# Adaptive feed-forward kernel on 8 cores: one quarter's squares moved to TensorE, one weight chunk widened by ScalarE, new instruction orders

## The diff under test

Quad 2 is taken out of the fourth-power path: its `fourth` on ScalarE and the second accumulating DMA go, and four `squares` calls of quad 2 come to TensorE. Chunk 4 is taken out of `DIRECT`, so its scaling is `scale` on VectorE and `widen` on ScalarE. The two bias products of y stand between `y_product(0)` and `y_product(1)`, `means(4)` stands ahead of `first_product(0, 0)`, the rows' second half is finished and stored in two pieces, and many calls change places in the three engines' lists.

```diff
-DIRECT = {0: 1, 4: 2, 5: 2, 6: 2, 8: 2, 9: 3, 10: 1, 11: 2, 12: 2}
+DIRECT = {0: 1, 5: 2, 6: 2, 8: 2, 9: 3, 10: 1, 11: 2, 12: 2}
...
+    OUTPUTS = [(0, slice(0, T)), (1, slice(0, T // 2)), (1, slice(T // 2, T))]
...
-            for m in range(MT):
-                sp.wait_ge(rows_ready, m + 1)
-                sp.dma_start(out[m * P:(m + 1) * P, :], x_sb[:, m, :]).then_inc(stored, 16)
+            for k, (m, cols) in enumerate(OUTPUTS):
+                sp.wait_ge(rows_ready, k + 1)
+                sp.dma_start(out[m * P:(m + 1) * P, cols], x_sb[:, m, cols]).then_inc(stored, 16)
...
             pool.dma_start(h[:, 0, :, :], h[:, 1, :, :], accum_op=ALU.add).then_inc(added, 16)
-            pool.wait_ge(fourth_ready, 3)
-            pool.wait_ge(added, 16)
-            pool.dma_start(h[:, 0, :, :], h[:, 2, :, :], accum_op=ALU.add).then_inc(added, 16)
...
@@ ScalarE
+            biases()
+            condition(0)
+            condition(1)
             digit(0)
-            digit(1)
             y_high(0)
             y_high(1)
+            digit(1)
             y_low(0)
             y_low(1)
...
             relu(0)
+            widen(4)
+            high(0)
+            digit(6)
             square(0)
-            digit(6)
-            high(0)
             digit(7)
+            relu(1)
             digit(8)
-            relu(1)
             widen(7)
+            high(1)
             square(1)
-            high(1)
             digit(9)
-            fourth(0)
             relu(2)
             widen(9)
             square(2)
             digit(10)
             relu(3)
+            fourth(0)
+            widen(10)
             fourth(1)
+            digit(11)
             square(3)
-            widen(10)
-            digit(11)
-            fourth(2)
-            high(3)
             widen(11)
             digit(12)
+            high(3)
             widen(12)
...
@@ VectorE
+            condition_product(0)
+            condition_sum(0)
+            condition_product(1)
+            condition_sum(1)
+            bias_low()
             absolute(0)
...
             scale_direct(0)
-            scale(1)
             level(2)
             absolute(3)
             difference(2)
+            scale(1)
             level(3)
...
-            scale_direct(4)
+            absolute(7)
+            scale(4)
             level(6)
-            absolute(7)
+            absolute(8)
             difference(6)
-            absolute(8)
...
             scale_direct(11)
+            fold(0)
+            scale(12)
+            fold(1)
             low(3)
-            scale(12)
-            fold(0)
-            fold(1)
             scale_direct(12)
...
-            for m in range(MT):
+            for m, cols in OUTPUTS:
                 dve.wait_ge(acc_full, m + 1)
-                nc.vector.scalar_tensor_tensor(out=x_sb[:, m, :], in0=acc_ps[:, m, :], scalar=rinv[:, m:m + 1],
-                                               in1=x_sb[:, m, :], op0=ALU.mult, op1=ALU.add).then_inc(rows_ready, 1)
+                nc.vector.scalar_tensor_tensor(out=x_sb[:, m, cols], in0=acc_ps[:, m, cols], scalar=rinv[:, m:m + 1],
+                                               in1=x_sb[:, m, cols], op0=ALU.mult, op1=ALU.add
+                                               ).then_inc(rows_ready, 1)
...
@@ TensorE
-            idle(14)
-            y_product(0)
-            pe.wait_ge(dve_consts, 8)
+            idle(13)
+            y_product(0, 0)
+            y_product(0, 1)
             means(0)
-            y_product(1)
-            means(1)
...
             y_bias(0)
             y_bias(1)
-            idle(2)
+            means(1)
+            y_product(1, 0)
+            y_product(1, 1)
+            idle(1)
             means(2)
-            idle(1)
             y_remainder(0)
             y_remainder(1)
-            idle(2)
+            idle(1)
             means(3)
+            idle(5)
+            means(4)
             first_product(0, 0)
-            means(4)
             first_product(1, 0)
-            idle(1)
             means(5)
...
             first_product(8, 0)
+            first_product(8, 1)
             means(11)
-            first_product(8, 1)
             projection(9, 0)
+            squares(2, 2, first=True)
+            squares(2, 1)
+            squares(2, 0)
             projection(9, 1)
             projection(9, 2)
+            means(12)
             projection(9, 3)
-            means(12)
-            squares(3, 0, first=True)
-            squares(3, 1)
+            squares(2, 3)
             projection(10, 0)
             projection(10, 1)
             projection(10, 2)
+            projection(10, 3)
+            squares(3, 1)
+            squares(3, 0)
             squares(3, 3)
-            squares(3, 2)
-            projection(10, 3)
             projection(11, 0)
             projection(11, 1)
             projection(11, 2)
             projection(11, 3)
-            fourths(last=True)
+            fourths()
+            squares(3, 2, last=True)
             last_projection(12)
```

More of the change, by code:

```diff
@@ L268, in _ @@
                 sp.dma_start(x_sb[:, m, :], x_tiles[:, m, :]).then_inc(x_in[m], 16)
-            for m in range(MT):
-                sp.wait_ge(rows_ready, m + 1)
-                sp.dma_start(out[m * P:(m + 1) * P, :], x_sb[:, m, :]).then_inc(stored, 16)
-            sp.wait_ge(stored, 16 * MT)
+            for k, (m, cols) in enumerate(OUTPUTS):
+                sp.wait_ge(rows_ready, k + 1)
+                sp.dma_start(out[m * P:(m + 1) * P, cols], x_sb[:, m, cols]).then_inc(stored, 16)
+            sp.wait_ge(stored, 16 * len(OUTPUTS))
         @block.gpsimd
@@ L351, in _, with biases, condition @@
             act.wait_ge(small_in, 16)
[L352 to L359, removed]
-            for m in range(MT):
+            def biases():
+                act.wait_ge(onehot8_ready, 1)
+                for b in range(B):
+                    nc.scalar.activation(bias_rhs[:, b, :], small_sb[0:N_SUBJ, S_SIDE:S_COND].bitcast(F32), ACT.Copy,
+                                         scale=onehot8[:, b:b + 1]).then_inc(bias_step, 1)
+                act.wait_ge(bias_step, B)
+                nc.scalar.copy(bias_hi[:, :, :], bias_rhs[:, :, :]).then_inc(bias_step, 1)
+            def condition(m):
+                act.wait_ge(dve_consts, 3)
                 act.wait_ge(picked, m + 1)
@@ L444, in fold @@
                 if step == 0:
-                    dve.wait_ge(added, 32)
+                    dve.wait_ge(added, 16)
                     nc.vector.tensor_tensor(fold_sb[:, :, :], h[:, 0, 0:2, :], h[:, 0, 2:4, :], ALU.add
@@ L492, in _, with condition_product @@
             cond = small_sb[:, S_COND:].bitcast(F32).rearrange("p (d n) -> p d n", n=N_SUBJ)
-            for m in range(MT):
+            def condition_product(m):
                 dve.wait_ge(cond_step, 3 + m)
@@ L497, in _, with condition_sum @@
                                         ALU.mult).then_inc(cond_step, 1)
+            def condition_sum(m):
                 dve.wait_ge(cond_step, 4 + m)
@@ L500, in _, with bias_low @@
                                         ).then_inc(picked, 1)
+            def bias_low():
+                dve.wait_ge(bias_step, B + 1)
+                nc.vector.tensor_tensor(bias_lo[:, :, :], bias_rhs[:, :, :], bias_hi[:, :, :].bitcast(F32),
+                                        ALU.subtract).then_inc(bias_lo_ready, 1)
+            condition_product(0)
[3 more added lines that the diff above has]
+            bias_low()
             absolute(0)
-            dve.wait_ge(bias_step, B + 1)
-            nc.vector.tensor_tensor(bias_lo[:, :, :], bias_rhs[:, :, :], bias_hi[:, :, :].bitcast(F32),
-                                    ALU.subtract).then_inc(bias_lo_ready, 1)
             level(0)
@@ L525, in _ @@
             level(5)
+            difference(5)
             absolute(6)
-            difference(5)
-            scale_direct(4)
+            absolute(7)
+            scale(4)
             level(6)
-            absolute(7)
+            absolute(8)
             difference(6)
-            absolute(8)
             level(7)
@@ L536, in _ @@
             level(8)
+            absolute(9)
+            scale_direct(6)
             difference(8)
-            absolute(9)
             scale(7)
-            scale_direct(6)
             level(9)
@@ L543, in _ @@
             difference(9)
+            scale_direct(8)
+            absolute(11)
+            level(10)
             low(0)
-            scale_direct(8)
-            level(10)
             scale(9)
-            absolute(11)
             difference(10)
             scale_direct(9)
+            absolute(12)
+            level(11)
+            scale(10)
             low(1)
-            level(11)
-            absolute(12)
-            scale(10)
             difference(11)
@@ L558, in _ @@
             scale_direct(10)
+            scale(11)
             level(12)
-            scale(11)
```

(48 more changed lines are left out.)

## The program it belongs to

```python
def _L0_cond_ref(x, subjects, weights, bias):
    w = weights[subjects]                       # x: (32, 64, 512), w: (32, 64, 64)
    b = bias[subjects]
    return jnp.einsum('bct,bcd->bdt', x, w) + b[:, :, None]

def _ternary_weight(w, group_size):             # group_size 64
    wb = w.astype(jnp.bfloat16)
    wg = wb.reshape(-1, group_size)
    scale = jnp.clip(jnp.mean(jnp.abs(wg), axis=-1, keepdims=True), 1e-08, None)
    q = jnp.clip(jnp.round(wg / scale), -1.0, 1.0)
    qs = (q * scale).reshape(w.shape).astype(w.dtype)
    return w + jax.lax.stop_gradient(qs - w)

def _L0_ffn_ref(x, W_fc, W_proj):               # W_fc (2048, 512), W_proj (512, 2048)
    w1 = _ternary_weight(W_fc, 64)
    h = jnp.square(jax.nn.relu(jnp.einsum('bsd,hd->bsh', x, w1)))
    hn = h * lax.rsqrt(mean(h * h, -1) + eps)
    w2 = _ternary_weight(W_proj, 64)
    return jnp.einsum('bsh,dh->bsd', hn, w2)

out = x + _L0_ffn_ref(_L0_cond_ref(x, itok, cond_weights, fside), W_fc, W_proj)
```

## Baseline

| | |
|---|---|
| time, median of 3 runs | 60.31 us (60.17 to 60.51) |
| profiled execution | 60.01 us, span of the slowest core 58.2 us |
| spans of the 8 cores | 57.4 to 58.2 us |
| TensorE busy (PE) | 51.5 us, 88% |
| TensorE weight loads (PEld) | 39.2 us, 67% |
| VectorE busy (DVE) | 48.7 us, 84% |
| ScalarE busy (ACT) | 42.0 us, 72% |
| GpSimd busy (POOL) | 10.4 us, 18% |
| two accumulating DMAs h<-h | 512 KB each, 4.5 us to landing (median) |
| two output stores | 256 KB each, 2.1 us to landing (median) |
| TensorE waiting for `w_abs` (L596 from L412) | 1.8 us in 4 waits, longest 0.8 us |

### Its profile

How to read it: one execution, slowest core, us unless ns; L and a number is a source line. 1 busy time by engine, 2 the same in 40 slices (tenths; PEclk the granted TensorE clock), 3 DMA queues, 4 the chain that set the end, 5 groups by cost and what they waited for, 6 DMA issues and landing times.

```text
span 58.2 us, 879 instructions; the slowest of 8 cores (57.4 to 58.2 us)
## 1 busy us (share of the span) xinstructions
PE 51.5 (88%) x303; PEld 39.2 (67%) x306; DVE 48.7 (84%) x86; ACT 42.0 (72%) x51; POOL 10.4 (18%) x24
## 2 busy tenths in 40 slices
PE   1999978994999999999999979999999999999700
PEld 0333656362977989997988959685878788588400
DVE  4379865685999999999999999999999998991730
ACT  4718422875899999999999999999999993500000
POOL 2999992000000000000000000006001400004000
PEclk9999999999999999999999999999999999999995
DMA  0799999999999999999995000000790295000054
GB/s 0 184 248 145 139 152 152 128 175 156 158 180 152 166 173 166 177 177 169 172 186 107 3 11 0 0 0 6 152 208 0 45 208 107 0 0 0 0 204 156
DMA packets 2884, 6.64 MB, mean 114 GB/s; under 512 B 320, under 2 KB 576, under 8 KB 2880
## 3 DMA queue, kind: packets, MB, share of 16 engines
q0 software_dynamic: 2160, 5.24, 56.6%
q1 hardware_dynamic: 720, 1.35, 8.4%
HBM read 9.21 MB, written 0.52 MB: 167 GB/s over the span
## 4 chain that ended last, share of the span: by engine, by line
ACT 40%; DMA 25%; issue 14%; PE 8%; DVE 4%; POOL 4%; POOLq 0%; ACTq 0%
DMA w_raw<-w_all 17%; ACT w_tern L302 16%; DMA h<-h 8%; ACT z_relu L316 6%; PE acc_ps L663 6%; ACT h L323 5%; ACT wt L309 5%; ACT h L340 4%; POOL w_raw L277 3%; ACT h_hi L344 3%; DVE x_sb L585 1%; PE gram_ps L632 1%; DVE fold_sb L446 1%; DVE w_diff L425 1%; DVE fold_sb L450 1%
## 5 line engine op out<-in xcount | busy, mean ns | idle before, releaser
L302 ACT ACTIVATE w_tern<-w_diff 128x1024 int16<-128x1024 bf16 (+2 forms) x13 | 16.1, 1248 | 3.5 <-DVE w_diff L425 3.5
L612 PE MATMUL z_ps<-y_hi,wt 128*128 128x256 f32 x64 | 16.8, 299 | 0.1
L612 PE MATMUL z_ps<-y_lo,wt 128*128 128x256 f32 x64 | 15.6, 282 | 0.0
L612 PEld LDWEIGHTS z_ps<-y_hi,wt 128*128 128x128 f32 x64 | 12.2, 190 | 1.1 <-ACT wt L309 0.7
L612 PEld LDWEIGHTS z_ps<-y_lo,wt 128*128 128x128 f32 x64 | 12.2, 191 | 0.1
L425 DVE TENSOR_TENSOR w_diff<-w_raw,w_level 128x1024 int16<-128x1024 int16 (+2 forms) x13 | 10.5, 809 | 0.1
L596 PE MATMUL mean_ps<-w_abs,block_mean 128*128 128x256 bf16 (+2 forms) x50 | 8.7, 296 | 2.0 <-DVE w_abs L412 1.8
L439 DVE TENSOR_TENSOR wt<-w_tern,w_level 128x1024 fp32r<-128x1024 int16 (+2 forms) x9 | 10.4, 1160 | 0.0
L649 PE MATMUL acc_ps<-wt,h_hi 128*128 128x512 f32 x24 | 9.7, 405 | 0.0
L649 PE MATMUL acc_ps<-wt,h_lo 128*128 128x512 f32 x24 | 9.4, 392 | 0.0
L309 ACT CAST wt<-w_tern 128x1024 fp32r<-128x1024 bf16 (+2 forms) x8 | 7.9, 984 | 0.9 <-DVE w_tern L432 0.9
(11 more groups left out here) (60 smaller groups left out, 56.5 us busy)
## 6 DMA issues: line engine op xcount, KB each, us to landing
w_raw<-w_all POOLq DMA_DIRECT2D x4, 512.0 KB, 21.7
w_raw<-w_all POOLq DMA_DIRECT2D x7, 256.0 KB, 11.7
h<-h POOLq DMA_DIRECT2D x2, 512.0 KB, 4.5
x_sb<-x SPq DMA_DIRECT2D x2, 256.0 KB, 5.4
out<-x_sb SPq DMA_DIRECT2D x2, 256.0 KB, 2.1
small_sb<-small SPq DMA_DIRECT2D x1, 291.0 KB, 3.0
w_raw<-w_all POOLq DMA_DIRECT2D x2, 128.0 KB, 6.6
```

The costliest lines, as they stand in the source:

```text
L302: nc.scalar.activation(part(w_tern, c).bitcast(I16), part(w_diff, c).bitcast(BF16), ACT.Tanh, scale=DIGIT_SCALE).then_inc(digit_ready, 1)
L612: mm = nc.tensor.matmul(z_ps[:, q % 2, j * ROWS:(j + 1) * ROWS], fc_stationary(q, j, t), y[:, t, :], start=(t == 0 and y is y_hi), stop=(t ...
```

## A guess before measuring

The prediction took TensorE to bound the kernel from about 20 us to the last projection; its terms, +1.7 +0.6 -0.2 -0.6 -0.2, summed to +1.3 us, or 61.6 us, lowered slightly to 61.4 us, range 60.0 to 62.1 us.

## Measured

The kernel now needs 2.0% more time.

| | before | after |
|---|---|---|
| time in the same comparison, median | 60.24 us (59.74 to 60.51) | 61.11 us (60.56 to 61.40) |
| ratio after to before, 95% interval | | 1.0196 [1.0139, 1.0254] |
| profiled execution | 60.01 us | 61.40 us |
| span of the slowest core | 58.2 us | 59.6 us |
| median of the eight cores' spans | 57.8 us | 58.05 us |

What follows compares the result with a forecast made beforehand.

Steps and rivals of the forecast that it cites:

- the squares add 1.7 us to it: TensorE, from about 20 us to the last projection: four added `squares` calls of quad 2 push the end by 1.7 us.
- The later start of the first products: TensorE, first products behind the means of chunk 4: start near 16.3 us, about 1.1 us comes back, net +0.6 us.
- The second adding DMA: Ahead of the fold: removing this DMA, which held the fold back by only 0.22 us, gives 0.2 us.
- The new orders: TensorE's waits for absolute values: the new orders, with VectorE winning half a microsecond, take out another 0.6 us.
- Three stores: Kernel end: the last store is half as large, against one more row operation; 0.2 us off.

## Afterwards

### Why the prediction was right about the time, and where its sum was wrong

The forecast was 61.4 us, slower by 1.1 us over a base of 60.31 us; 61.11 us was measured, against 60.24 us for the kernel before, a ratio of 1.0196 [1.0139, 1.0254]. The direction and the size came out, but not from the terms of the sum, so the closeness is luck. Two of the five terms measured zero, the largest came out at half to two thirds of its size, the gain from the second adding DMA at about twice its size, and the low clock was not in the sum at all. Without a low clock the changed kernel took 60.3 us (median of four executions), 1.1 us under the forecast and some 0.5 us above the 59.9 us of the kernel before.

**The main cause of the outcome is twofold.** First, quad 2's squares on TensorE: put alone on the kernel before they lengthen TensorE's dense stretch from 40.13 to 40.93 us, and the time by a ratio of 1.0119 [1.004, 1.0198]. On the median core that kernel is 1.05 us behind (58.55 against 57.5 us); the rest of the change takes about half of that back, which leaves the changed kernel some 0.5 us behind (57.9 to 58.0 us). Taking quad 2's squares out of the changed kernel brings its median core to 56.9 us. Second, the new front, that is the biases between the two products of y with fewer fillers around them, and with them small changes of order on VectorE and ScalarE: with it TensorE's clock falls to half on one or two of the eight cores, in the traces near 10 us. A core with a low mean clock (under 0.98) stood in 10 of 14 executions of the changed kernel and in 1 of 43 of the kernel before. In the profiled execution that lasted about 3.4 us on two cores and made them end at 59.3 and 59.6 us, beside 57.6 to 58.3 us on the other six. The metric is the slowest core, so one such core sets the time. Two of the four executions behind the 61.11 us had one (61.40 and 61.16 us, against 60.56 and 61.07 us). Over all fourteen, the ten executions with a low core have a median of 61.5 us, the four without one 60.3 us. With the new front alone on the kernel before, 9 of 12 executions had it, and with three filler matmuls of 512 columns put into the changed kernel behind the first product of y, 1 of 10.

Step by step:

- *TensorE bounds the stretch, and the squares add 1.7 us to it.* The work was sized well: in the changed kernel the twelve records of three calls take 1.25 us to the next matmul's start and the four of the last call 0.36 us, 1.61 us in all. The step from work to time failed. On the kernel before the squares cost 0.8 us, in the changed order 1.08 us (taken out of the changed kernel, the dense stretch falls from 39.18 to 38.1 us). The rest took the place of waits that the prediction did not look for: 5.00 of 5.00 us busy in two stretches was read as "no waits" for all 35 us, while the same core was busy 4.59 of 5.00 us from 30 to 35 us and 4.88 of 5.00 us from 50 to 55 us. Without the squares the changed order has TensorE waiting for weights that VectorE scales and widens (0.7 us in two waits on core 1), so the squares' 1.6 us move the end by 1.1 us only; the prediction didn't ask what TensorE would wait for without them.
- *The later start of the first products costs 0.6 us net.* It costs nothing that shows. On undisturbed cores they began about 1 us later (14.61 to 15.53 us against 13.45 to 14.57 us), not 1.7 us, and the products of chunk 2 began no later than before (16.97 to 17.90 us against 17.42 to 18.30 us). With the first product put back ahead of the means of chunk 4, it began about 1.5 us sooner against the end, and the end stayed: the third group of products waits for ScalarE's widening of chunk 2 either way (ended at 16.87 us, group began at 16.92 us; in the changed kernel 17.19 and 17.35 us on core 1). The prediction added up TensorE's list from its first product and did not look for the first product that another engine gates.
- *The second adding DMA gives 0.2 us, as TensorE's wait behind it was as short as the fold's.* This was read too small. The fold waited 0.22 us for the DMA, but TensorE lost more behind the fold: from the last projection ahead of the fold's products to the first behind them it took 0.97 us on the slowest core and 1.09 us on core 1 of the kernel before, and 0.59 us with the squares put in and the DMA out, so 0.4 to 0.5 us went. How much of that the DMA alone would give was not run; the 0.8 us for the squares holds it.
- *The new orders give 0.6 us.* This was right in size. From the first product of chunk 2 to the first projection it took 17.9 us on seven cores before (on core 1 from 17.83 to 35.73 us) and 17.28 us on six cores after (on core 1 from 17.35 to 34.63 us), with the same work between. Chunk 4's new way of scaling is in this 0.6 us too.
- *Three stores give 0.2 us.* They give nothing: from the start of the last projection matmul to the end of the span it is 3.64 us on core 1 in both kernels (54.26 to 57.9 us, 54.16 to 57.8 us). What the smaller store gains and what the third row operation costs were not measured apart.
- *Not in the sum: the clock.* This is the step that was missing. The two stretches of the profile that the prediction read stood at full clock, and the fillers in the diff, 13, 1, 1 for 14, 2, 1, 2 in the front, were not asked what they do for the clock. The Trainium skill states in "TensorE: Matmul & The Clock Gate", Part 1, that TensorE's default state is throttled and that activity releases the throttle; on the slowest core of the kernel before TensorE was busy 4.41 us of the 5.00 us from 5 to 10 us and 4.05 us of the next 5.00 us, less full than anywhere later in the kernel's work, and a diff that rearranges work just there could have been read as a risk to the clock.

What stays open is where on the time line the 0.5 us of the median core lie. The traced stretches of undisturbed cores sum to nearly nothing (the dense stretch is 0.95 us shorter and begins about 1 us later), but the kernel before was traced once, in an execution with its median core at 57.8 us, and over 43 executions that is 57.5 us. Which part of the front lets the clock fall, the place of the biases or the missing fillers, wasn't told apart, nor were the changed orders of VectorE and ScalarE. With TensorE's old front put back into the changed kernel, 3 of 14 executions still showed it, more often than the kernel before; VectorE kept its new order there. What sets off one core and not its neighbour isn't settled by idle time: a core that idled 1.14 us ahead of the means of chunk 0 kept its clock, one that idled 0.75 us lost it. In the one traced execution with TensorE's old front and a low clock, the struck core had idled 1.95 us there and stood at 0.50 until about 17.5 us, so that case may have another cause.

### What to carry to other kernels

On a metric of the slowest of eight cores, read the clock and the span of every core, in every execution, before adding up costs: the changed front costs nothing on the median core (57.5 us with it alone and without it) and loses 1.5 us on the one or two cores that count. Don't trim filler matmuls ahead of a dense stretch as if they were idle time: three more of them brought the low clock from 10 in 14 executions to 1 in 10. When three engines are all nearly full, part of any added work takes the place of waits for the others, and only the rest moves the end (here 0.8 to 1.1 us of 1.6 us). So look for the waits, and for the product that another engine gates, before adding up one engine's list.

### What the runs showed of the hardware

- TensorE's clock is granted to each core by itself: in one execution two cores on different dies stood at 0.50 (1.2 GHz) from about 10.2 to 13.6 us while six stood at 1.00 (2.4 GHz). Before it fell, core 0 had done the first product of y (128 columns a matmul), idled 0.75 us, and done the means of chunk 0 (128 columns) and the biases (8 rows of the array).
- The same eight matmul records of the second product of y took 2.02 us on core 0 at the low clock and 1.11 us on core 1.
- From 15 to 55 us TensorE was busy for 40.00 of 40.00 us on the slowest core of the changed kernel, at a granted clock of 1.00, while the other seven cores ran the same work; the mean clock of the undisturbed cores was 0.989 to 1.000. The Trainium skill, "TensorE: Matmul & The Clock Gate", Part 1 (seeing it yourself), tells of a limit at 13/16 of the clock once three cores of a die run dense matmuls; no stretch of these traces shows it.
